# MLP's first product over two units at once, as fp32r halves, with the low half of the turned rows made by VectorE

## The chip, the cores and the metric

The kernel runs on one core of a Trainium2 chip. The metric is device time in microseconds of one execution. The engines are TensorE (PE; its weight loads are listed as PEld), VectorE (DVE), ScalarE (ACT), GpSimd (POOL) and SyncE (SP, which issues the DMAs).

## The reference

4096 tokens of 256 numbers go through two branches, whose results are multiplied and added to the input.

```python
xn = _layernorm(x)
s = _L0_attn_ref(xn, ...)        # linear attention with decay: 16 heads of 32, over chunks of 128 tokens here
g = _silu(_L0_ffn_ref(xn, ...))  # two layers of local attention and a gated MLP
x = x + s * g
```

One layer of the second branch, with DIM = 256, 8 heads of 64, windows of 128 tokens, and HID = 682:

```python
q, k, v = split(shift_token(x) @ wqkv)          # then l2norm, scales, rotary positions
x = x + local_attention(q, k, v) @ wo
h = layernorm(shift_token(x)) * lg + lb
a, g = split(h @ w1 + b1)                        # w1 is 256 x 1364: the MLP's first product
x = x + (a * gelu(g)) @ w2 + b2                  # the MLP's second product
```

All operands are float32.

## The kernel before

A *unit* is one window of 128 tokens in one of the two layers, so there are 64 units. One pass of the loop (an *iteration*) does four things for four different units: the projections of unit u, the local attention of the unit before it (a), the MLP of the one before that (m), and in layer 1 the end of unit f. The linear attention runs beside them, one chunk of 128 tokens in two iterations. An *odd* iteration makes its q, k and v (`one`) and its scores. An *even* iteration, the next one, makes its gate and output (`two`).

Nothing is scheduled by a program. Each engine has its own `body`, and its instructions stand in the order in which they are written there. Engines wait for each other on counters called `Steps`: `mlp_dve.at("ga", m)` is the count at which VectorE has done step `ga` of unit m. An instruction that waits holds up all behind it on its engine.

The names that matter here:

- A product written with `mm` is a float32 matmul, which shows in the trace as two instructions. One written with `mm3` cuts each operand into a high and a low fp32r half and does three products (low by high, high by low, high by high). The projections, `wo` and the linear attention's projections are already done in that way.
- `hT_n` is the turned, normalised row block of unit m: ScalarE makes it from PSUM with gain and offset. `hidden` multiplies it by `w1_s`, 12 blocks of 128 columns, of which the first six are the values and the last six the gates. TensorE puts four gates into bank 6, four values into bank 7, and the last two of each into bank 6.
- ScalarE's Gelu writes `gel` (L944 for the first four gates, L846 for the last two). VectorE's `gated` (L1279) and `hidden_tail` (L1132) write `hid`, value plus bias times Gelu.
- `mlp_out` multiplies `hid` by `w2_s`, and VectorE adds the residual (L1501).
- In an odd iteration VectorE's L1305 sums the squares of q and k, L1435 adds the shifted keys to the keys of the linear attention (`kadd`), L1243 makes the low halves of the turned q and k of the local attention (`qT`, `kT`), and L1111 and L1112 multiply the scores by the decay (`decay_scores`). POOL's L702 subtracts the row maximum, and its L727 scales the kept keys (`kkeep`), which `kadd` waits for.
- TensorE starts each iteration with the local scores `att_scores("a", ...)` (L1572).

## Time and profile before

| | before |
|---|---|
| time, median of 3 runs | 1954.19 us (1948.88 to 1954.39) |
| span of the profiled execution, first to last instruction | 1947.0 us |
| TensorE busy | 1897.5 us, 97% |
| VectorE busy | 1734.0 us, 89% |
| ScalarE busy | 1220.0 us, 63% |
| GpSimd busy | 1060.6 us, 54% |
| granted TensorE clock, mean | 0.998 of full speed |

The span is the only time that the profiled execution shows of itself; the median of the runs lies 7.2 us above it. A busy share is a mean over the span: it does not say which engine is waited for in which part of an iteration.

### The profile page before, as it was taken

To read this page: it belongs to the slowest core of one execution; us is meant where nothing else is said; L and a number is where in the kernel's file an instruction comes from. 1 tells how busy PE (TensorE), PEld (TensorE's weight loads), DVE (VectorE), ACT (ScalarE), POOL (GpSimd) and SP (SyncE) were. 2 spreads that over 40 slices of the span, in tenths; PEclk is the share of its full clock that TensorE was granted. 3 is DMA by queue.
4 is the path that set the end of the run, shared out by engine and by line. 5 is a ranking of instruction groups with operands and counts; after the bars stand their busy time and mean duration, and the time that the engine had idled before them with its cause. 6 is when DMAs were issued, how large, how long until landed. Compare 5 with 4: busy or idle time off the path is not lost.

```text
span 1947.0 us, 49031 instructions
## 1 busy us (share of the span) xinstructions
PE 1897.5 (97%) x15178; PEld 1634.0 (84%) x15178; DVE 1734.0 (89%) x5212; ACT 1220.0 (63%) x2926; POOL 1060.6 (54%) x1004
## 2 busy tenths in 40 slices
PE   5899999999999999999999999999999999999998
PEld 3788888888888888888788888888888888888887
DVE  6999899998899998899888899999899898999896
ACT  4565665666656666656666567666566666666664
POOL 3565655655556656556454565564554554564552
PEclk9999999999999999999999999999999999999999
DMA  5001000010000000000211111111111111111101
GB/s 205 24 28 31 22 27 27 24 32 25 27 24 26 28 30 23 26 30 22 66 63 44 44 34 43 35 32 30 40 35 40 38 32 30 40 35 35 41 24 34
DMA packets 81152, 72.76 MB, mean 37 GB/s; under 512 B 13484, under 2 KB 74344, under 8 KB 81096
## 3 DMA queue, kind: packets, MB, share of 16 engines
q1 hardware_dynamic: 81096, 72.05, 12.0%
q8 instruction: 31, 0.51, 0.1%
q14 instruction: 25, 0.20, 0.0%
HBM read 42.64 MB, written 16.78 MB: 31 GB/s over the span
## 4 chain that ended last, share of the span: by engine, by line
PE 63%; DVE 15%; issue 10%; ACT 5%; POOL 5%; DVEq 1%; DMA 1%; SPq 0%; POOLq 0%; ACTq 0%
PE bank L1525 37%; PE bank L1530 15%; PE bank L1537 9%; PE bank L1572 2%; POOL mix_work L727 2%; DVE prob L1048 1%; DVE rot L1447 1%; POOL k_carry L723 1%; DVE mix_work L1112 1%; DVE prob L1067 1%; ACT prob L824 1%; DVE mix_work L1111 1%; DVE hid L1279 1%; ACT prob L833 1%; ACT rot L912 1%
## 5 line engine op out<-in xcount | busy, mean ns | idle before, releaser
L1525 PE MATMUL bank<-hT_n,w_s 128*128 128x128 f32 x3072 | 399.6, 280 | 1.1 <-ACT hT_n L907 0.9
L1525 PEld LDWEIGHTS bank<-hT_n,w_s 128*128 128x128 f32 x3072 | 367.0, 191 | 28.6 <-issue 21.4
L824 ACT ACTIVATE prob<-prob,row_min 128x256 f32<-128x256 f32 x512 | 256.7, 504 | 177.6 <-DVE row_min L1048 176.1
L1530 PE MATMUL bank<-wqkv_s,xT 128*128 128x512 f32 x1152 | 316.3, 410 | 5.1 <-DVE xT L1248 1.9
L663 POOL TENSOR_TENSOR inv_norm<-sq_clip,half_neg 128x8 f32<-128x8 f32 x128 | 273.3, 2136 | 52.1 <-DVE sq_clip L1310 52.0
L1530 PEld LDWEIGHTS bank<-wqkv_s,xT 128*128 128x128 f32 x1152 | 205.9, 190 | 53.3 <-DVE wqkv_s L1225 3.7
L713 POOL TENSOR_TENSOR rot_other<-raw,rot_t 128x256 f32<-128x256 f32 x256 | 197.2, 800 | 82.4 <-ACT raw L793 82.4
L1048 DVE CUSTOM_DVE_ANT_0 prob<-bank,table,inv_norm 128x256 f32<-128x256 f32 x512 | 226.3, 479 | 3.2 <-issue 2.8
L1525 PE MATMUL bank<-w_s,hid 128*128 128x256 f32 x768 | 200.0, 384 | 0.0
L1067 DVE TENSOR_SCALAR prob<-prob,row_inv 128x256 f32<-128x256 f32 x384 | 159.0, 456 | 6.8
L793 ACT ACTIVATE pT<-bank 128x512 f32<-128x512 f32 x256 | 139.9, 607 | 30.2 <-PE bank L1537 30.1
L1537 PE MATMUL bank<-table,prob 128*128 128x128 f32 x1024 | 144.6, 274 | 1.5 <-DVE prob L1067 1.5
L1525 PEld LDWEIGHTS bank<-w_s,hid 128*128 128x128 f32 x768 | 131.2, 190 | 14.1 <-DVE hid L1279 0.2
L1572 PEld LDWEIGHTS bank<-kT,qT 64*128 64x128 f32 x1536 | 99.5, 186 | 49.4 <-issue 31.7
L1525 PE MATMUL bank<-pT,v_loc 128*64 128x128 f32 x2048 | 140.1, 279 | 0.8 <-ACT pT L793 0.7
L793 ACT ACTIVATE oT<-bank 128x256 fp32r<-128x256 f32 x128 | 50.3, 393 | 131.2 <-PE bank L1525 131.2
L1572 PE MATMUL bank<-kT,qT 64*128 64x256 f32 x1536 | 125.7, 296 | 4.0 <-DVE row_min L1048 3.6
L663 POOL TENSOR_TENSOR small_h<-small_h,half_neg 128x1 f32<-128x1 f32 x64 | 35.5, 555 | 171.9 <-DVE small_h L1292 171.9
L1537 PEld LDWEIGHTS bank<-table,prob 128*128 128x128 f32 x1024 | 119.9, 143 | 6.8 <-DVE prob L1067 2.0
L1525 PE MATMUL bank<-v_mix,mix_work 128*128 128x33 f32 x1024 | 124.8, 266 | 0.0
L1525 PEld LDWEIGHTS bank<-v_mix,mix_work 128*128 128x128 f32 x1024 | 124.5, 191 | 0.0
L1525 PEld LDWEIGHTS bank<-pT,v_loc 128*64 128x64 f32 x2048 | 109.2, 136 | 16.6 <-ACT pT L793 1.6
(180 smaller groups left out, 4314.4 us busy)
## 6 DMA issues: line engine op xcount, KB each, us to landing
k_prev<-k_carry SPq DMA_DIRECT2D x32, 224.0 KB, 2.5
x_s<-in_L_attn_x SPq DMA_DIRECT2D x32, 128.0 KB, 2.1
rot_s<-in_rotary SPq DMA_DIRECT2D x64, 64.0 KB, 2.0
rows_normalised<-xh SPq DMA_DIRECT2D x32, 128.0 KB, 1.7
y_n<-rows_normalised SPq DMA_DIRECT2D x32, 128.0 KB, 2.1
x_between_layers<-x SPq DMA_DIRECT2D x32, 128.0 KB, 1.7
s_between_passes<-s_out SPq DMA_DIRECT2D x32, 128.0 KB, 1.7
x_s<-x_between_layers SPq DMA_DIRECT2D x32, 128.0 KB, 2.1
```

Of the source, the lines that this page charges most:

```text
L663: return pool.tensor_tensor(out, in_, half_neg[:, 0:w], ALU.pow)
L713: ins = pool.tensor_tensor(o5[:, a, :, s, :], r5[:, a, :, 1 - s, :], rot_t[:, 2 + a, s, :].unsqueeze(1).to_broadcast([P, H, HD // 2]), ALU ...
L723: pool.tensor_tensor(k_carry[:, :].rearrange("p (h d) -> p h d", d=MD), k_h, k_smear[:, :].unsqueeze(2).to_broadcast([P, MH, MD]), ALU.mul ...
L727: pool.tensor_tensor(k_h, k_h, k_keep[:, :].unsqueeze(2).to_broadcast([P, MH, MD]), ALU.mult).then_inc(mix_pool.done("kkeep"), 1)
L793: return act.activation(out, in_, ACT.Copy)
L824: ins = act.activation(prob[:, h, :], prob[:, h, :], ACT.Exp, bias=row_min[:, c:c + 1], scale=-1.0, accum_out=row_sum[:, c:c + 1])
L1048: ins = dve.tensor_tensor_reduce(prob[:, h, :], b[:, j * 2 * P:(j + 1) * 2 * P], mask, inv_norm[:, a.parity, h:h + 1], 3e38, ALU.add, ALU.min,
L1067: ins = dve.tensor_scalar(prob[:, h, :], prob[:, h, :], row_inv[:, c:c + 1], None, ALU.mult)
L1525: return pe.matmul(out, lhsT, rhs, start=first, stop=last)
L1530: ins = pe.matmul(out, halved(left[:, a]), halved(right[:, b]), start=first and n == 0, stop=last and n == 2)
L1537: ins = pe.transpose(out[:, j * P:(j + 1) * P], part, ident)
L1572: ins = pe.matmul(banks[s][:, j * 2 * P:(j + 1) * 2 * P], halved(qT[rows, lo_q, h // 2, :]), halved(kT[rows, lo_k, h // 2, :, :].rearrange ...
```

## The change

The MLP no longer runs once per iteration on one unit. Units are taken in pairs (`pair_of`). The first product of a pair is done in an odd iteration, for 256 tokens at a time, and its second product in the even iteration that follows. The first product goes through `mm3`, so w1 is cut into halves at the start of each layer (`cut_w1`), and the turned rows `hT` have a high half, which ScalarE writes, and a low half, which VectorE makes in `low_hidden` as the difference of a full-width copy by ScalarE and the high half. Each of the three rounds of the first product fills one PSUM bank with two blocks of gates and another with two blocks of values, so a round waits for the readers of the round before. The last 42 gates and 42 values share one block of 128 columns. `x1b` moves to another place in GpSimd's order, several buffers are laid over others, and the ends of the units in layer 1 come two iterations later, so the loop runs two iterations longer.

```diff
+        def pair_of(i):
+            n = (i.low - 3) // 2 if i.c == 1 else (i.low - 4) // 2
+            return Chunk(i.k - 2 + i.c, n) if 0 <= n < PAIRS else None
...
 # ScalarE
-                    for c in range(DC):
-                        ins = act.activation(hT_n[:, c, :], mlp_bank[1][:, c * P:(c + 1) * P], ACT.Identity,
-                                             bias=offset[:, c:c + 1], scale=gain[:, c:c + 1])
+                for c in range(DC):
+                    act.activation(halved(hT[:, 0, c, :]), mlp_bank[1][:, c * PAIR:(c + 1) * PAIR], ACT.Identity,
+                                   bias=offset[:, c:c + 1], scale=gain[:, c:c + 1])
+                for c in range(DC):
+                    ins = act.activation(hT_full[:, c, :], mlp_bank[1][:, c * PAIR:(c + 1) * PAIR], ACT.Identity,
+                                         bias=offset[:, c:c + 1], scale=gain[:, c:c + 1])
...
 # VectorE
+            def gated(p, r):
+                bias = b1_cols(pair_layer(p))
+                dve.wait_ge(mlp_pe.sem, mlp_pe.at(f"a{r}", p))
+                dve.wait_ge(mlp_act.sem, mlp_act.at(f"g{r}", p))
+                for s in range(2):
+                    j = 2 * r + s
+                    part, b = (slice(0, P), mlp_bank[1]) if j < HB else (slice(0, TAIL), mlp_bank[0])
+                    ins = dve.scalar_tensor_tensor(hid[part, j, :], b[part, s * PAIR:(s + 1) * PAIR],
+                                                   bias[part, j:j + 1], gel[part, r % 2, s, :], ALU.add, ALU.mult)
+                ins.then_inc(mlp_dve.done(f"a{r}"), 1)
+            def low_hidden(p):
+                dve.wait_ge(mlp_act.sem, mlp_act.at("ht", p))
+                dve.tensor_tensor(halved(hT[:, 1]), hT_full, hT[:, 0], ALU.subtract).then_inc(mlp_dve.done("hl"), 1)
+            def second_sum(p):
+                dve.wait_ge(mlp_pe.sem, mlp_pe.at("w", p))
+                dve.wait_ge(att_pool.sem, att_pool.at("x1b", member(p, 1)))
...
+                dve.tensor_tensor(x2[:, :, :], mlp_bank[1][:, :].rearrange("p (c d) -> p c d", c=2), x1b[:, :, :], ALU.add)\
+                   .then_inc(mlp_dve.done("x"), 1)
...
 # TensorE
-                        ins = mm(b[:, (at + j) * P:(at + j + 1) * P], w1_s[:, c, (first + j) * P:(first + j + 1) * P],
-                                 hT_n[:, c, :], c == 0, c == DC - 1)
+                    ins = mm3(b[:, at * PAIR:(at + 1) * PAIR], w1_s[:, :, c, col:col + P], hT[:, :, c, :],
+                              c == 0, c == DC - 1)
...
+            def gates(p, r, y):
+                if r == 0:
...
+                    pe.wait_ge(mlp_dve.sem, mlp_dve.at("hl", p))
+                    if y is not None:
+                        pe.wait_ge(mix_act.sem, mix_act.at("gt", y))
+                else:
+                    pe.wait_ge(mlp_act.sem, mlp_act.at(f"g{r - 1}", p))
...
+            def values(p, r):
+                if r > 0:
+                    pe.wait_ge(mlp_dve.sem, mlp_dve.at(f"a{r - 1}", p))
...
```

On TensorE, the second half of an odd iteration stood as follows before, from the first turning of the linear attention's queries (`table,mix_work`) to the end of the iteration; `table,rot` is the turning of q and then of k for the local attention, and what stands in brackets are the counters waited for.

```order
L1537 MATMUL bank<-table,mix_work 128x128 [waits mix_dve,mix_act]
L1537 MATMUL bank<-table,rot 128x128 [waits proj_dve,proj_act]
L1537 MATMUL bank<-table,mix_work 128x128 [waits mix_dve]
L1530 MATMUL bank<-wo_s,oT 128x256 [waits att_dve]
L1525 MATMUL bank<-w_s,hid 128x256 [waits mlp_dve]
L1537 MATMUL bank<-table,rot 128x128 [waits proj_dve]
L1525 MATMUL bank<-qT_mix,kT_mix 128x128 [waits mix_act]
L1525 MATMUL bank<-w_s,hid 128x256 x2
```

The same stretch in the changed kernel:

```order
L1606 MATMUL bank<-table,mix_work 128x128 [waits mix_dve,mix_act]
L1599 MATMUL bank<-hT,w_s 128x256 [waits mlp_dve]
L1606 MATMUL bank<-table,rot 128x128 [waits proj_dve,proj_act]
L1606 MATMUL bank<-table,mix_work 128x128 [waits mix_dve]
L1599 MATMUL bank<-wo_s,oT 128x256 [waits att_dve]
L1599 MATMUL bank<-hT,w_s 128x256 [waits mlp_act]
L1606 MATMUL bank<-table,rot 128x128 [waits proj_dve]
L1599 MATMUL bank<-hT,w_s 128x256 [waits mlp_dve]
L1594 MATMUL bank<-qT_mix,kT_mix 128x128 [waits mix_act]
```

Three blocks of the first product now stand there: the second round of values ahead of the turning of q, and the third round of gates and of values on both sides of the turning of k. The first and the last of them wait for VectorE's `gated`. The second product is gone from the odd iteration.

On VectorE, the same part of an odd iteration, from `kadd` to the first multiplication by the decay, stood like this before:

```order
L1435 TENSOR_TENSOR mix_work<-mix_work,k_prev 128x512 [waits k_shifted,mix_pool]
L1236 TENSOR_TENSOR oT<-bank,oT 128x256 [waits att_act]
L1279 SCALAR_TENSOR_TENSOR hid<-bank,cols,gel 128x128 [waits mlp_act,mlp_pe]
L1279 SCALAR_TENSOR_TENSOR hid<-bank,cols,gel 128x128 x3
L1447 TENSOR_TENSOR rot<-rot,inv_norm 128x512 [waits proj_dve,proj_pool]
L1243 TENSOR_TENSOR qT<-bank,qT 128x512 [waits proj_act]
...
L1132 SCALAR_TENSOR_TENSOR hid<-bank,cols,gel 128x128 [waits mlp_act]
L1124 TENSOR_TENSOR x<-bank,xn 128x256 [waits att_pe]
L1243 TENSOR_TENSOR kT<-bank,kT 128x4x128 [waits proj_act]
...
L1111 TENSOR_TENSOR mix_work<-bank,table 128x256 [waits mix_pe]
```

And in the changed kernel:

```order
L1508 TENSOR_TENSOR mix_work<-mix_work,k_prev 128x512 [waits k_shifted,mix_pool]
L1194 SCALAR_TENSOR_TENSOR hid<-bank,cols,mix_work 128x256 [waits mlp_act,mlp_pe]
L1318 TENSOR_TENSOR oT<-bank,oT 128x256 [waits att_act]
L1520 TENSOR_TENSOR rot<-rot,inv_norm 128x512 [waits proj_dve,proj_pool]
L1325 TENSOR_TENSOR qT<-bank,qT 128x512 [waits proj_act]
...
L1194 SCALAR_TENSOR_TENSOR hid<-bank,cols,mix_work 128x256 [waits mlp_act,mlp_pe]
L1183 TENSOR_TENSOR x<-bank,xn 128x256 [waits att_pool,att_pe]
L1325 TENSOR_TENSOR kT<-bank,kT 128x4x128 [waits proj_act]
...
L1194 SCALAR_TENSOR_TENSOR hid<-bank,cols,mix_work 42x256
L1168 TENSOR_TENSOR mix_work<-bank,table 128x256 [waits mix_pe,mlp_dve]
```

The three rounds of `gated` stand at three places, each with two instructions of twice the width, and the last of them now stands ahead of the decay (`gel` lies in the part of `mix_work` that the decay writes).

## Rows read from the trace of the kernel before

**Rows 1.** The page, part 1: busy time of each engine.

```profile
PE 1897.5 (97%) x15178; PEld 1634.0 (84%) x15178; DVE 1734.0 (89%) x5212; ACT 1220.0 (63%) x2926; POOL 1060.6 (54%) x1004
```

**Rows 2.** Windows: an even and an odd iteration of layer 0, one of layer 1.

```profile
601.34:632.79 31.45, 30.98 (x243) 27.25 (x242) 28.38 (x91) 18.79 (x44) 15.61 (x15) 1.00 0.08 25
632.79:660.76 27.97, 27.91 (x233) 23.63 (x232) 25.53 (x77) 18.63 (x48) 18.26 (x19) 1.00 0.09 28
...
1434.94:1465.70 30.76, 30.72 (x245) 27.29 (x244) 27.54 (x85) 19.04 (x46) 14.08 (x12) 1.00 0.11 31
```

Columns of rows 2: stretch, its length, busy time of PE, PEld, DVE, ACT and POOL (instructions), granted clock, DMA share, GB/s.

**Rows 3.** Chain of waits in those two iterations: start, us, what it went through.

```profile
612.83 5.91 PE bank L1525 x58
...
641.79 0.46 ACT hT_n L907
...
650.13 1.99 POOL mix_work L727
```

**Rows 4.** Instruction groups of TensorE, whole span: busy us, mean ns, idle before.

```profile
L1525 PE MATMUL bank<-hT_n,w_s 128*128 128x128 f32 x3072 | 399.6, 280 | 1.1 <-ACT hT_n L907 0.9 <-ACT gel L944 0.2
...
L1525 PE MATMUL bank<-w_s,hid 128*128 128x256 f32 x768 | 200.0, 384 | 0.0
...
L1530 PE MATMUL bank<-wo_s,oT 128*128 128x256 f32 x768 | 107.2, 290 | 0.9 <-DVE oT L1236 0.9
```

**Rows 5.** Timeline of TensorE, odd iteration: start, us, instruction.

```profile
632.79 0.98 PE L1572 MATMUL bank<-kT,qT 64*128 64x256 f32 x12
...
642.97 1.95 PE L1525 MATMUL bank<-hT_n,w_s 128*128 128x128 f32 x16
...
653.48 0.60 PE L1537 MATMUL bank<-table,rot 128*128 128x128 f32 x4
...
654.33 1.66 PE L1530 MATMUL bank<-wo_s,oT 128*128 128x256 f32 x12
655.83 1.03 PE L1525 MATMUL bank<-w_s,hid 128*128 128x256 f32 x4
...
660.76 0.97 PE L1572 MATMUL bank<-kT,qT 64*128 64x256 f32 x12
```

**Rows 6.** Timeline of ScalarE, odd iteration.

```profile
641.45 0.80 ACT L907 ACTIVATE hT_n<-bank,cols 128x128 f32<-128x128 f32 x2
...
649.21 0.40 ACT L793 ACTIVATE oT<-bank 128x256 fp32r<-128x256 f32 x1
...
654.24 0.61 ACT L793 ACTIVATE qT<-bank 128x512 fp32r<-128x512 f32 x1
```

**Rows 7.** Timeline of VectorE, odd iteration.

```profile
643.67 1.21 DVE L1305 TENSOR_REDUCE sq_sum<-rot 128x16 f32<-128x1024 f32 x1
...
653.11 0.68 DVE L1435 TENSOR_TENSOR mix_work<-mix_work,k_prev 128x512 f32<-128x512 f32 x1
...
654.05 1.11 DVE L1279 SCALAR_TENSOR_TENSOR hid<-bank,cols,gel 128x128 f32<-128x128 f32 x4
...
656.18 0.68 DVE L1243 TENSOR_TENSOR qT<-bank,qT 128x512 fp32r<-128x512 f32 x1
...
658.40 0.68 DVE L1243 TENSOR_TENSOR kT<-bank,kT 128x512 fp32r<-128x512 f32 x1
...
659.32 0.41 DVE L1111 TENSOR_TENSOR mix_work<-bank,table 128x256 f32<-128x256 f32 x1
```

**Rows 8.** Timeline of VectorE, even iteration; in brackets idle time and its releaser.

```profile
618.38 0.42 DVE L1236 TENSOR_TENSOR oT<-bank,oT 128x256 fp32r<-128x256 f32 x1 [1.56 <-ACT oT L793]
...
624.17 1.31 DVE L1447 TENSOR_TENSOR rot<-rot,inv_norm 128x512 f32<-128x512 f32 x1
```

**Rows 9.** Timeline of GpSimd, one row in each of the two iterations.

```profile
623.87 1.06 POOL L751 TENSOR_TENSOR state<-state,table 128x528 f32<-128x528 f32 x1
...
642.76 1.96 POOL L702 TENSOR_TENSOR mix_work<-mix_work,qk_max 128x1024 f32<-128x1024 f32 x1 [1.41 <-DVE qk_max L1373]
```

More of the change, by code:

```diff
@@ L542, in body @@
                 mix, _, y = linear(i)
+                p = pair_of(i)
+                loads = i.back(4) if NW + 4 <= i.low < UNITS + 4 else None
                 if 2 <= i.low + 1 < NW:
@@ L977, in body @@
                         .then_inc(mix_act.done("kt"), 1)
+                if p is not None and i.c == 1:
+                    gates(p, 2)
                 if proj is not None:
@@ L1379, in body @@
                     scores("b1", a, att_bank[0])
+                if p is not None and i.c == 1:
+                    low_hidden(p)
                 if one is not None:
@@ L1428, in body @@
                     cut_wo(WO_CUT[i.low])
-                if m is not None and one is None:
-                    gated(m)
                 if one is not None:
@@ L1454, in body @@
                     gate_read(two)
-                if m is not None and one is None and i.low != UNITS:
-                    hidden_tail(m)
                 if u is not None:
@@ L1460, in body @@
                     norm1(nxt)
-                if m is not None and one is not None:
-                    hidden_tail(m)
+                if p is not None and i.c == 1:
+                    gated(p, 1)
                 if two is not None and i.low < UNITS:
@@ L1813, in body @@
                     state_sum(two, 1)
-                if m is not None and one is None and i.low != UNITS:
-                    mlp_out(m, 0, 2)
                 if one is not None:
```

381 lines of the change are left out of this document (212 added, 169 removed).

## The prediction

> **What bounds the kernel now.** I read the page's busy times first: TensorE is busy for 97% of the span, VectorE for 89% [rows 1]. By these shares alone every microsecond taken from TensorE would be a microsecond off the time. The share is a mean, so next come the windows of the two kinds of iteration [rows 2]. An even iteration takes 31.45 us, the odd one after it 27.97, 59.42 the pair. TensorE is without work for 0.47 us of the even one and 0.06 of the odd one. VectorE has 28.38 and 25.53 us of work in them. Then the chain of waits, in which I looked at what it goes through in each [rows 3]. In the even iteration it is TensorE's from the gate's product on (one piece of it is 5.91 us long). In the odd one it is not: it leaves TensorE after the start, runs through VectorE's scores, ScalarE's `hT_n`, GpSimd's `kkeep` and VectorE's rotary work, and ends on VectorE. TensorE is full in the odd iteration too, but a second chain is just as long there. So work taken from TensorE pays in the even iterations and not in the odd ones; and what the change puts on the other chain is paid for in the odd ones.
>
> **TensorE's work.** The first product took 399.6 us for 64 units, 12.49 a pair [rows 4]. Afterwards a pair takes 11 blocks of 2 x 3 fp32r products, 66 of 256 columns. `wo` is 768 of that shape for 107.2 us, 0.140 each, which gives 9.21. A pair saves 3.28 us, all pairs 105. In the even iteration the product of one unit goes (6.24 and 0.2 for two turnings) and the second product of one more unit comes (200.0 us by 64, 3.1): 3.3 us less. In the odd iteration 6.24 and 3.1 go and 9.21 and 0.2 come: nothing. If `wo`'s price were too low by a tenth, 0.9 a pair would be lost.
>
> **The odd iteration, on the other engines.** I count from its start, 632.79 [rows 5], and look where each step was and where it comes to stand.
>
> Low half. VectorE's place for it is ahead of L1305, which began at 10.88 [rows 7]. It is 512 columns wide with both operands in SBUF, like `kadd`, 0.68 us [rows 7]. So `hT` is whole at 11.6. TensorE came to this product at 10.18 [rows 5], now 0.2 later with two more turnings: it waits 1.2 us. What is queued behind is the local attention's first values and all that follows.
>
> Turned rows. ScalarE did two instructions of 128 columns in 0.80 us [rows 6] and will do four of 256. Were width free, four would take 1.6 (0.8 more); were the cost all width, 3.2 (2.4 more). Its 512-column copy takes 0.61 [rows 6] against 0.40 here, so 256 columns lie near 0.47, and I take 1.1 more. ScalarE ran without a gap from there to 649.21, so the turned probabilities, the exponentials and what VectorE and GpSimd make from them up to `kkeep` come later by up to that. I carry 0.9 to `kadd` (0.5 to 1.1, as one or another engine had a moment to spare). `kadd` began at 20.32 and ended with the next start at 20.93 [rows 7]; now 21.8.
>
> First round of `gated`. Four instructions of 128 columns took 1.03 start to start [rows 7]. Two of 256 have half the starts and the same width: between 0.5 and 1.0, I take 0.8. It ends at 22.6, and TensorE's second round of values waits for it, since it writes the bank that is read there. TensorE would be there at 21.0: from 11.6, add the two blocks (1.5 each, which is `wo`'s 654.33 to 655.83 for the same 12 instructions [rows 5]), and what stood between the first gates and the turning of q apart from the first product. So it waits 1.6 us.
>
> Turning of q. It stands behind that block: 22.7 + 1.5 = 24.2. ScalarE takes it up 0.64 later and copies for 0.60 [rows 5, 6], so VectorE's `qT` starts at 25.5, where it was at 23.39 [rows 7]: 2.1 late, and VectorE idles for it.
>
> Turning of k. TensorE goes on at 25.05 (0.85 for the turnings, 653.48 to 654.33 [rows 5]) with `wo`, 1.5, the third gates, 1.5, and the turning of k; ScalarE must do the Gelu of the third gates (0.8) ahead of the copy of k (0.6). VectorE's `kT` starts at about 29.6, where it was at 25.61 [rows 7]: 4.0 late.
>
> Third round. `gated` for round 2 (0.8) stands ahead of the decay. That began 0.92 after `kT` [rows 7], at 26.53; now at 31.3. The next iteration's scores write the bank that the decay reads, so TensorE cannot begin it before 32.0, where it was 27.97: **the odd iteration is 4.1 us longer**. VectorE begins the next one 4.4 late (4.8 less the residual, which moves to the even iteration; 256 columns like the decay's 0.41 [rows 7]).
>
> **The even iteration.** If TensorE sets it, it is 3.3 us shorter than before, counted from the scores that start it: 4.4 - 3.3, a pair of 1.1 more. If VectorE does, it has these gains until the output projection, which waits for its last low half: the 1.03 of the first `gated` and the idle 1.56 for ScalarE's `oT` [rows 8], 2.6 in all, and TensorE still has one group of the second product more behind it (0.9): 4.4 - 2.6 + 0.9, a pair of 2.7 more. VectorE's list is the longer one by this count, but some of its instructions there are stretched by GpSimd (below) and may fall otherwise; I take the middle, **1.9 us a pair**, 61 us over 32 pairs.
>
> **The ends.** The last pair has its two products alone at the end, 9.2 + 6.2 against 6.2 + 3.1 for one unit: 6 us. The cuts of w1 are 2816 columns each on VectorE, 3.7 us by `kadd`'s row, one of them in an iteration that has no MLP any more: 4 us. The moved DMAs (both windows stored after the second sum, the s and x loads two iterations later) have an iteration or more until their data is used, and I cost them at nothing; if the last unit's load and store are uncovered that is a few us more. The moved `x1b` is one GpSimd instruction, well ahead of its next need.
>
> **The sum.** 61 + 10 = 71 us on a span of 1947.0, so 2018 there. The runs' median lies 7.2 above the span, and I forecast **2025 us**.
>
> **Rivals.**
> (a) *TensorE sets the odd iteration after all* (faster). The chain through ScalarE and GpSimd has slack that I don't see, and only the low half's wait stays: 1.2 - 3.3, -2.1 a pair, 1954 - 67 + 10 = 1897. With no wait either it is 1859. It decides as soon as the wait of the second values is under half a microsecond. For it speaks that 97%; against it, the chain [rows 3].
> (b) *Gain and loss cancel*: the odd one is longer by the two waits alone (2.8), and the even one has the full 3.3: 1954 - 16 + 10 = 1948. The third round would have to be hidden.
> (c) *The low half is blocked by GpSimd.* L702 runs from 9.97 to 11.93 of the odd iteration [rows 9], over the new instruction. In the even one VectorE's L1447, 512 columns with two SBUF operands, took 1.31 us where it began 0.30 after a GpSimd instruction of 1.06 [rows 8, 9]; `kadd`, of the same width, took 0.68 [rows 7]. If the low half has to wait for L702 in that way, `hT` is whole at 12.6 and TensorE waits 1.1 longer; I hold that this is taken back at the second values, where it would wait anyway. If it is not, 1.1 a pair comes on top: 2060. The Trainium skill, "SBUF — State Buffer", section "Who interferes with whom", says that such an instruction and a GpSimd instruction that reads SBUF shut each other out for a whole instruction, the later one waiting. The two rows agree with it.
>
> **How the numbers follow.** My forecast 0.65, (a) 0.12 with one wait and 0.05 with none, (b) 0.08, (c) 0.10. The forecast's own range is 1980 to 2055: 1.1 to 2.7 a pair, and 0.4 of `kadd` either way. The range 1930 to 2060 leaves out (a). 0.3% of the time, 6 us, is about what a measurement of this kernel can tell from no change. Faster: (a) and a third of (b), 0.20; same 0.05; slower 0.75.
>
> **What would show it.** The first product about 290 us busy; TensorE with about 1 us of idle time at the first gates of each pair and 1.5 at its second values, released by VectorE; the scores of the even iteration released by the decay; odd iterations near 32 us, even ones near 29. It is wrong if the odd iterations stay under 29 us: then the second chain had slack. It is also wrong if the blocks of the first product take other than 1.5 us.

## The result and the profile after

| | before | after |
|---|---|---|
| time, median of 4 runs, us | 1951.99 (1948.88 to 1954.39) | 2067.41 (2066.61 to 2081.54) |
| ratio | | 1.0615 (1.0581 to 1.0649) |
| span of the profiled execution, us | 1947.0 | 2065.8 |
| granted TensorE clock, mean | 0.998 | 0.970 |

The change makes the kernel 6% slower: 118.8 us of span, where 71 were forecast. Part 1 of the page after, busy time of each engine, and from part 5 the two groups of the MLP:

```profile
PE 1862.6 (90%) x14218; PEld 1578.4 (76%) x14218; DVE 1763.8 (85%) x5023; ACT 1136.3 (55%) x2675; POOL 1058.6 (51%) x1005
...
L1599 PE MATMUL bank<-hT,w_s 128*128 128x256 f32 x2112 | 302.4, 293 | 80.8 <-DVE hT L1200 59.4
...
L1594 PE MATMUL bank<-w_s,hid 128*128 128x256 f32 x768 | 202.1, 387 | 1.3 <-DVE hid L1194 1.3
```

TensorE is no longer full: 97% became 90% [rows 1]. The first product fell from 399.6 to 302.4 us [rows 4], as it should, and now has 80.8 us of idle time in front of it. No engine is full in the mean, so the time is in waits. The windows of the changed kernel in layer 0 (columns as in rows 2): an odd iteration and the even one after it, both with stretches at a lower granted clock, then the next odd one and an earlier even one, both at full clock:

```profile
597.19:630.46 33.27, 29.55 (x241) 25.66 (x240) 27.11 (x77) 20.84 (x49) 19.28 (x19) 0.95 0.11 34
630.46:660.34 29.88, 29.59 (x204) 24.56 (x204) 27.46 (x85) 13.84 (x34) 14.79 (x14) 0.94 0.05 15
660.34:692.87 32.53, 28.30 (x241) 24.42 (x240) 27.08 (x77) 20.73 (x49) 19.73 (x19) 1.00 0.11 35
567.54:597.19 29.65, 28.41 (x204) 23.58 (x204) 27.25 (x85) 13.84 (x34) 14.55 (x14) 1.00 0.05 15
```

The odd iteration grew from 27.97 to 32.53 us [rows 2]; TensorE has 28.30 us of work in it and 4.2 of idle time. The even one fell from 31.45 to 29.65, or to 29.88 where the clock was lower. TensorE's timeline of the odd iteration (start, us, instruction, and in brackets the idle time before it and what ended it):

```profile
672.87 1.69 PE L1599 MATMUL bank<-hT,w_s 128*128 128x256 f32 x12 [1.97 <-DVE hT L1200]
...
683.01 1.68 PE L1599 MATMUL bank<-hT,w_s 128*128 128x256 f32 x12 [0.50 <-DVE hid L1194]
...
688.25 0.60 PE L1606 MATMUL bank<-table,rot 128*128 128x128 f32 x4
...
691.29 0.43 PE L1606 MATMUL bank<-table,xn 128*128 128x128 f32 x2 [0.62 <-DVE xn L1076]
692.87 0.54 PE L1641 MATMUL bank<-kT,qT 64*128 64x256 f32 x2 [1.15 <-DVE mix_work L1169]
```

VectorE in the same iteration, and under it the GpSimd instruction that lies over the low half:

```profile
671.23 1.58 DVE L1200 TENSOR_TENSOR hT<-gate_go,hT 128x512 fp32r<-128x512 f32 x1
...
681.49 0.69 DVE L1508 TENSOR_TENSOR mix_work<-mix_work,k_prev 128x512 f32<-128x512 f32 x1
682.09 0.86 DVE L1194 SCALAR_TENSOR_TENSOR hid<-bank,cols,mix_work 128x256 f32<-128x256 f32 x2
...
685.80 0.69 DVE L1325 TENSOR_TENSOR qT<-bank,qT 128x512 fp32r<-128x512 f32 x1 [1.48 <-ACT qT L831]
...
690.15 0.69 DVE L1325 TENSOR_TENSOR kT<-bank,kT 128x512 fp32r<-128x512 f32 x1 [1.67 <-ACT kT L831]
...
691.08 0.86 DVE L1194 SCALAR_TENSOR_TENSOR hid<-bank,cols,mix_work 128x256 f32<-128x256 f32 x2
692.06 0.42 DVE L1168 TENSOR_TENSOR mix_work<-bank,table 128x256 f32<-128x256 f32 x1
```

```profile
670.31 1.95 POOL L733 TENSOR_TENSOR mix_work<-mix_work,qk_max 128x1024 f32<-128x1024 f32 x1 [1.42 <-DVE qk_max L1446]
```

The chain is the one that was forecast, place for place. Counted from the iteration's start (forecast in brackets): kadd 21.15 (a delay of 0.83; 0.9), second values 22.67 (22.7), qT 25.46 (25.5), kT 29.81 (29.6), decay 31.72 (31.3), next scores 32.53 (32.0). Only the low half is off: 1.58 us where 0.68 was taken, under GpSimd's subtraction, so that TensorE waits 1.97 at the first gates and then only 0.50 at the second values.

In the even iteration the moved `x1b` stands ahead of GpSimd's `k_carry`. Under that lies VectorE's rotary sum (L1500, 1024 columns with both operands in SBUF). The low half `oT` for the output projection stands behind the rotary sum, and TensorE waits for it. GpSimd, VectorE and TensorE in the even iteration at full clock:

```profile
584.21 1.11 POOL L775 TENSOR_TENSOR x1b<-x,b_s 128x256 f32<-128x256 f32 x1
585.28 1.26 POOL L787 TENSOR_TENSOR k_carry<-k_carry,gate_go 128x512 f32<-128x512 f32 x1
...
585.41 2.22 DVE L1500 TENSOR_TENSOR rot<-rot,rot_other 128x1024 f32<-128x1024 f32 x1
...
589.25 0.41 DVE L1318 TENSOR_TENSOR oT<-bank,oT 128x256 fp32r<-128x256 f32 x1
...
591.97 0.93 DVE L1160 TENSOR_TENSOR state<-bank,state 32x66 f32<-32x66 f32 x4 [1.12 <-POOL state L795]
...
589.71 1.68 PE L1599 MATMUL bank<-wo_s,oT 128*128 128x256 f32 x12 [0.77 <-DVE oT L1318]
```

VectorE also waits 1.12 us for GpSimd's scaling of the state, behind all that; e6 below tells the two waits apart.

And the last pair, which stands alone at the end of TensorE's timeline:

```profile
2037.16 0.63 PE L1606 MATMUL bank<-table,h_n 128*128 128x128 f32 x4 [1.16 <-DVE x1b L1208]
2040.53 9.61 PE L1599 MATMUL bank<-hT,w_s 128*128 128x256 f32 x66 [2.75 <-DVE hT L1200]
2051.45 5.45 PE L1594 MATMUL bank<-w_s,hid 128*128 128x256 f32 x24 [1.31 <-DVE hid L1194]
```

The same stretch of the kernel before, with its last unit:

```profile
1932.95 0.41 PE L1537 MATMUL bank<-table,h_n 128*128 128x128 f32 x2
1934.26 5.62 PE L1525 MATMUL bank<-hT_n,w_s 128*128 128x128 f32 x48 [0.90 <-ACT hT_n L907]
1939.72 2.76 PE L1525 MATMUL bank<-w_s,hid 128*128 128x256 f32 x12
```

### The profile page after: what moved, and what is told of

It is laid out like the page before. It is cut to its first block, busy times and chain, and to the rows that moved or that the text cites. A ratio compares the mean times of both kernels' runs of the same rounds, so it can differ in the third digit from the quotient of the medians.

```text
span 2065.8 us, 46178 instructions
## 1 busy us (share of the span) xinstructions
PE 1862.6 (90%) x14218; PEld 1578.4 (76%) x14218; DVE 1763.8 (85%) x5023; ACT 1136.3 (55%) x2675; POOL 1058.6 (51%) x1005
## 4 chain that ended last, share of the span: by engine, by line
issue 27%; PE 27%; DVE 18%; POOL 16%; ACT 10%; POOLq 1%; DVEq 1%; DMA 0%; SPq 0%; ACTq 0%
PE bank L1599 13%; PE bank L1594 10%; PE bank L1606 3%; POOL gate_go L789 3%; POOL rot_other L744 2%; POOL inv_norm L693 2%; POOL x1b L775 2%; DVE prob L1124 2%; POOL k_carry L787 1%; ACT prob L862 1%; ACT gate_go L897 1%; ACT prob L871 1%; DVE prob L1105 1%; DVE hid L1194 1%; POOL small_h L693 1%
## 5 line engine op out<-in xcount | busy, mean ns | idle before, releaser
L1599 PE MATMUL bank<-hT,w_s 128*128 128x256 f32 x2112 | 302.4, 293 | 80.8 <-DVE hT L1200 59.4
L1599 PEld LDWEIGHTS bank<-hT,w_s 128*128 128x128 f32 x2112 | 273.1, 194 | 102.8 <-DVE hT L1200 66.5
L1599 PE MATMUL bank<-wqkv_s,xT 128*128 128x512 f32 x1152 | 336.6, 430 | 13.0 <-DVE xT L1330 9.1
L693 POOL TENSOR_TENSOR inv_norm<-sq_clip,half_neg 128x8 f32<-128x8 f32 x128 | 255.9, 2000 | 88.7 <-DVE sq_clip L1382 82.4
L1599 PEld LDWEIGHTS bank<-wqkv_s,xT 128*128 128x128 f32 x1152 | 219.0, 202 | 67.6 <-DVE xT L1330 13.6
L1641 PE MATMUL bank<-kT,qT 64*128 64x256 f32 x1536 | 134.7, 311 | 38.8 <-DVE mix_work L1169 37.5
L1124 DVE TENSOR_SCALAR prob<-prob,row_inv 128x256 f32<-128x256 f32 x384 | 149.3, 430 | 6.8
L1594 PE MATMUL bank<-pT,v_loc 128*64 128x128 f32 x2048 | 148.7, 290 | 0.7 <-ACT pT L831 0.7
L1500 DVE TENSOR_TENSOR rot<-rot,rot_other 128x1024 f32<-128x1024 f32 x64 | 128.1, 2002 | 1.8
L909 ACT ACTIVATE mix_work<-bank,cols 128x256 f32<-128x256 f32 x192 | 84.0, 475 | 77.4 <-PE bank L1599 76.6
```

The costliest lines, as they stand in the source:

```text
L693: return pool.tensor_tensor(out, in_, half_neg[:, 0:w], ALU.pow)
L909: ins = act.activation(gel[out, r % 2, s, :], mlp_bank[0][part, s * PAIR:(s + 1) * PAIR], ACT.Gelu, bias=bias[part, HC + j:HC + j + 1])
L1124: ins = dve.tensor_scalar(prob[:, h, :], prob[:, h, :], row_inv[:, c:c + 1], None, ALU.mult)
L1500: dve.tensor_tensor(rot[:, :], rot[:, :], rot_other[:, :], ALU.add)\
L1594: return pe.matmul(out, lhsT, rhs, start=first, stop=last)
L1599: ins = pe.matmul(out, halved(left[:, a]), halved(right[:, b]), start=first and n == 0, stop=last and n == 2)
```

## The experiments

All runs, with the mean length of a pair of iterations in each layer. I took it from TensorE's timeline of the profiled execution, start to start of the first local scores, over 12 pairs of layer 0 (from the fifth iteration that has scores on) and 12 of layer 1 (the last ones), so that the start, the turn of layers and the end stay out. Each ratio is against runs of the kernel before that were made beside that run; their median lay between 1951.99 and 1954.90 us, so two times of the table can differ by 3 us for that alone.

| run | time, us | ratio to before (95%) | pair, layer 0 | pair, layer 1 |
|---|---|---|---|---|
| before | 1951.99 | | 59.49 | 58.99 |
| after | 2067.41 | 1.0615 (1.0581 to 1.0649) | 62.53 | 62.46 |
| e1_values_late | 2058.66 | 1.0550 (1.0529 to 1.0572) | 62.56 | 61.55 |
| e2_decay_first | 2065.88 | 1.0586 (1.0565 to 1.0607) | 62.14 | 62.13 |
| e3_k_first | 2042.00 | 1.0475 (1.0447 to 1.0502) | 61.38 | 61.48 |
| e4_three_moves | 2036.36 | 1.0440 (1.0415 to 1.0464) | 61.33 | 61.57 |
| e5_rows_early | 2091.61 | 1.0694 (1.0663 to 1.0725) | 63.13 | 62.97 |
| e10_rows_early_xh_late | 2088.30 | 1.0699 (1.0670 to 1.0728) | 62.78 | 62.84 |
| e6_x1b_late | 2046.14 | 1.0483 (1.0449 to 1.0516) | 61.46 | 61.60 |
| e11_low_from_psum | 2051.32 | 1.0489 (1.0469 to 1.0510) | 61.40 | 61.55 |
| e14_wait_filled | 2067.69 | 1.0592 (1.0570 to 1.0614) | 62.26 | 62.39 |
| e7_moves_and_rows | 2014.53 | 1.0306 (1.0273 to 1.0339) | 60.44 | 60.79 |
| e8_all_moves | 1994.08 | 1.0215 (1.0187 to 1.0243) | 59.77 | 60.10 |
| e9_fewer_waits | 1984.05 | 1.0162 (1.0143 to 1.0181) | 58.70 | 60.34 |
| e12_all_and_psum | 1974.13 | 1.0104 (1.0086 to 1.0121) | 57.97 | 59.95 |
| e13_end_split | 2031.62 | 1.0405 (1.0384 to 1.0425) | 57.98 | 63.97 |
| e15_store_late | 1949.39 | 0.9986 (0.9977 to 0.9996) | 57.96 | 58.27 |

Theory A is the prediction's: the odd iteration is set by what stands on VectorE between kadd and the decay. Its rivals: the low half's wait sets it (C), or only the sum of VectorE's work does (D).

**e1_values_late: the second values behind the turning of q.**

```diff
-                if hidden_pair is not None:
-                    values(p, 1)
                 if u is not None:
                     turn_q(u)
...
                         .then_inc(mix_pe.done("kt"), 1)
+                if hidden_pair is not None:
+                    values(p, 1)
```

> Only TensorE's order differs from the changed kernel: the second round of values stands behind the turning of q and of the linear attention's keys. Theory A (the odd iteration is set on VectorE by what stands between kadd and the decay: the turnings of q and k and the third gated): qT comes about 1.8 us earlier, but kT still stands behind the third gates, so the decay comes only as much earlier as TensorE's wait at the second values was long, 0.5 us a pair in layer 0 and 1.2 in layer 1: about 2040 us (2025 to 2055). Theory B (the late turning of q alone is what counts): the 2.1 us of qT are all given back, about 2000. Theory C (the odd iteration's loss comes from the low half's wait, ahead of all this): no change, 2067.

VectorE, an odd iteration of layer 0 (from 599.03):

```profile
623.25 0.69 DVE L1325 TENSOR_TENSOR qT<-bank,qT 128x512 fp32r<-128x512 f32 x1 [0.23 <-ACT qT L831]
...
628.70 0.69 DVE L1325 TENSOR_TENSOR kT<-bank,kT 128x512 fp32r<-128x512 f32 x1 [2.68 <-ACT kT L831]
```

qT came at 24.22 and not 25.46, but kT at 29.67 and not 29.81: VectorE now waits 2.68 us there in place of 1.67. So the late turning of q, forecast as 2.1 us, cost nothing of its own (rival B is out). In layer 0 nothing is left of the gain (its odd iterations take 32.39 us at full clock, but 33.90 where it is lower), in layer 1 0.9 us a pair: less than theory A said (2025 to 2055).

**e2_decay_first: the third gated behind the decay.** Its Gelu lies in `rot_other`, which is dead by then.

```diff
-                if p is not None and i.c == 1:
-                    gated(p, 2)
...
                     decay_scores(one, 2)
...
                     decay_scores(one, 3)
+                if p is not None and i.c == 1:
+                    gated(p, 2)
```

> The third round's Gelu goes into a buffer of its own (the part of the rotary product that is dead by then), so VectorE multiplies by the decay first and does the third gated behind it. Theory A (the third gated stands in the way of the decay, and the next scores wait for the decay): the decay comes 0.9 us earlier and the 0.86 us of gated fall where VectorE waited for the next scores, so a pair is 0.9 shorter: about 2038 us. Theory D (VectorE's whole list sets the pair, so its order does not matter): no change, 2060 to 2070.

Windows of an even and an odd iteration:

```profile
631.37:661.68 30.31, 28.63 (x205) 23.77 (x206) 27.90 (x87) 14.64 (x35) 14.47 (x14) 1.00 0.06 19
661.68:693.34 31.66, 28.29 (x242) 24.41 (x241) 26.33 (x75) 19.93 (x48) 19.77 (x19) 1.00 0.10 31
```

The odd one is 0.87 us shorter, the even one 0.4 to 0.7 longer: most of `gated` only changed place, since VectorE's order decides the even iteration of the changed kernel too. The time is the one that D named, and A's 2038 did not come; that order matters all the same, e3 shows.

**e3_k_first: the turning of k ahead of the third gates.** ScalarE's copy of kT goes ahead of the third Gelu as well.

```diff
+                if u is not None:
+                    turn_k(u)
                 if hidden_pair is not None:
                     gates(p, 2, y)
...
-                if u is not None:
-                    turn_k(u)
```

> The turning of k on TensorE stands ahead of the third gates, and ScalarE copies kT ahead of the third Gelu. Theory A: kT comes about 1.5 us or more earlier; the decay still stands behind the third gated, which waits for the third values, so it comes 0.5 to 1.0 earlier: 2035 to 2050 us. Theory B' (the late turning of k alone is what counts): the 1.7 us that VectorE waits at kT are given back, about 2010. Theory C: no change.

25 us less: of the three moves this is the one that carries. In an odd iteration at full clock (31.40 us) the decay starts at 30.59 and not at 31.72; VectorE does not wait at kT any more, but 0.55 us at the third `gated`. As theory A says.

**e4_three_moves: all three, and the linear attention's scores ahead of the third gates.**

```diff
                 if u is not None:
                     turn_k(u)
+                if one is not None:
+                    pe.wait_ge(mix_act.sem, mix_act.at("kt", one))
+                    pe.wait_ge(mix_act.sem, mix_act.at("qt", one))
+                    mix_scores(one)
                 if hidden_pair is not None:
                     gates(p, 2, y)
```

> The three moves of the other runs together, and the linear attention's scores ahead of the third gates on TensorE: nothing of the third round stands ahead of the decay any more. Theory A: VectorE waits neither at qT nor at kT for long, the decay comes about 3 us earlier, the odd iteration is near 29.5 us, the even one as it was: 2067 less 90, about 1975 us (1955 to 2000). Theory C (the low half's wait at the first gates sets it): under 1 us a pair, 2035 or more. Theory D (VectorE's list): under 0.5 a pair, 2050 or more.

```profile
557.10:587.63 30.53, 28.45 (x205) 23.64 (x204) 27.36 (x85) 15.07 (x37) 14.44 (x14) 1.00 0.06 19
587.63:618.20 30.57, 28.15 (x241) 24.37 (x241) 26.99 (x76) 19.38 (x46) 19.83 (x19) 1.00 0.11 32
```

The windows show why 1975 did not come: the odd iteration fell to 30.57, and there TensorE itself sets it, with 28.15 us of work, 1.96 of waiting for the low half and 0.46 for the copy of v; the even one rose to 30.53, since the third `gated` lies in it. Two chains are equally long, and each fix uncovers the next.

**e5_rows_early: the low half ahead of GpSimd's subtraction.** TensorE turns the rows ahead of the second projection, ScalarE copies them ahead of the weighing of a1.

```diff
                     dve.tensor_reduce(qk_max[:, :], heads(qk), AX_X, ALU.max).then_inc(mix_dve.done("max"), 1)
+                if p is not None and i.c == 1:
+                    low_hidden(p)
...
                     scores("b1", a, att_bank[0])
-                if p is not None and i.c == 1:
-                    low_hidden(p)
```

> Against the changed kernel only the making of the turned rows moves: TensorE turns them ahead of the second projection of the local attention, ScalarE writes both copies ahead of the weighing of a1, and VectorE makes the low half right behind the row maxima, so that it begins ahead of GpSimd's subtraction and not under it. All theories: the low half takes about 0.7 us in place of 1.58, and TensorE's wait at the first gates falls from about 2 us to 0.5 or less. Theory A (the low half's wait is taken back at the second values, since VectorE's chain sets the odd iteration): the wait appears at the second values, and the time stays at 2050 to 2070 us. Theory C (it sets the odd iteration): 2 us a pair are given back, about 2003 us.

VectorE, and TensorE's second values, in an odd iteration (from 609.08):

```profile
618.88 0.68 DVE L1200 TENSOR_TENSOR hT<-gate_go,hT 128x512 fp32r<-128x512 f32 x1
619.48 2.01 DVE L1091 TENSOR_SCALAR xh<-xn,small_x 128x256 f32<-128x256 f32 x1
```

```profile
631.86 1.68 PE L1599 MATMUL bank<-hT,w_s 128*128 128x256 f32 x12 [1.94 <-DVE hid L1194]
```

The low half takes 0.68, so the 1.58 were blocking; the first gates start without a wait. But the wait comes back at the second values, 1.94 in place of 0.50, as theory A said, and C is excluded for the changed kernel's order. The block went over to the next instruction, xh: 2.01 us. The Trainium skill, "SBUF — State Buffer", section "Who interferes with whom", says that a `tensor_scalar` from SBUF to SBUF can take both port pairs, and is then shut out as well; the row agrees. What nobody expected is that the run is 24 us slower than the changed kernel.

**e10_rows_early_xh_late: the same, with xh behind the squares and v.**

```diff
-                if 1 <= i.low < NW:
+                if 1 <= i.low < NW and one is None:
                     norm3(u)
...
                                       ALU.add).then_inc(mix_dve.done("v"), 1)
+                    if 1 <= i.low < NW:
+                        norm3(u)
```

> The changed kernel with the early turned rows (2091.6 us by itself) and, besides, the xh of an odd iteration behind the squares and v, so that neither it nor the low half stands on VectorE while GpSimd subtracts. Theory P (the early rows cost time because the blocking only went over to xh, 2 us, and with it to all scores behind it): the loss goes, 2045 to 2068 us. Theory Q (it costs time because ScalarE weighs a1 and squares later): no change against 2091.6.

No change: it was not xh (theory P falls). kadd stands at 21.04 us, 0.1 from where it was, since ScalarE is without a gap up to there. The odd iterations are of two kinds: 32.4 us at a granted clock of 1.00, and about 34.0 at a lower one, behind the 1.94 us wait. Between the starts that the table takes, the slow ones alone make the loss, as far as the rows show (0.3 and 0.4 us a pair); that was not tried by itself.

**e6_x1b_late: x1b behind the scaling of the state, in even iterations.**

```diff
-                    pool.tensor_tensor(x1b[:, m.parity, :], x1[:, m.parity, :], b2_s[:, :],
-                                       ALU.add).then_inc(att_pool.done("x1b"), 1)
+                if i.c == 1:
+                    add_b2()
...
                                        ALU.mult).then_inc(state_pool.done("sdec"), 1)
+                if i.c == 0:
+                    add_b2()
```

`add_b2` is the block that stood there, as a function.

> Against the changed kernel only GpSimd's x1b moves in the even iterations, back behind the scaling of the state (there it was in front of the gate). VectorE waits about 1.0 us for that scaling in an even iteration. Theory V (VectorE sets the even iteration): up to 1.0 us a pair, about 2035 us (2030 to 2050). Theory T (TensorE's work, some of it at half clock, sets the even iteration): no change, 2060 to 2070.

```profile
565.17:594.14 28.97, 28.47 (x205) 23.59 (x205) 26.66 (x85) 13.85 (x34) 14.54 (x14) 1.00 0.05 16
```

GpSimd, VectorE and TensorE in the same iteration (at full clock, like 567.54 to 597.19 above):

```profile
581.83 1.65 POOL L792 TENSOR_TENSOR k_carry<-k_carry,gate_go 128x512 f32<-128x512 f32 x1
...
583.02 1.54 DVE L1507 TENSOR_TENSOR rot<-rot,rot_other 128x1024 f32<-128x1024 f32 x1
...
586.65 1.69 PE L1606 MATMUL bank<-wo_s,oT 128*128 128x256 f32 x12
...
588.91 0.93 DVE L1167 TENSOR_TENSOR state<-bank,state 32x66 f32<-32x66 f32 x4 [0.95 <-POOL state L800]
```

The even iteration is 0.8 us shorter in both layers and the time 21 us less, as theory V had it. But the wait that the expectation named is still there: 0.95 us for the scaling of the state, where it was 1.12. What changed lies ahead of it. Counted from the iteration's start, GpSimd's `k_carry` now ends at 18.31 us and not at 19.00, with no `x1b` in front. VectorE's rotary sum begins at the same place (17.86 and 17.87) and ends 1.1 us behind `k_carry` in both kernels, so it takes 1.54 and not 2.22 (1.56 in the kernel before, at 620.82). The low half of `oT` comes 0.7 earlier, and TensorE's wait of 0.77 us for it is gone: 29.65 us at full clock became 28.97, of which TensorE works 28.47. So with `x1b` moved back it is TensorE that sets the even iteration. A pair of layer 0 gains 1.07 us: 0.68 in this way, and the rest because its iterations all ran at full clock here. One GpSimd instruction that the prediction costed at nothing was a fifth of the whole loss.

**e11_low_from_psum: ScalarE writes the high half alone.** VectorE makes the low half from PSUM; the offset goes into b1, once a layer.

```diff
-                dve.tensor_tensor(halved(hT[:, 1]), hT_full, hT[:, 0], ALU.subtract)
+                for c in range(DC):
+                    dve.scalar_tensor_tensor(halved(hT[:, 1, c, :]), mlp_bank[1][:, c * PAIR:(c + 1) * PAIR],
+                                             gain[:, c:c + 1], hT[:, 0, c, :], ALU.mult, ALU.subtract)
```

> Against the changed kernel only the turned rows' making differs: the offset of the normalisation is folded into b1 once a layer (44 small products on TensorE, an estimate of 5 to 9 us a layer from the 0.12 us of an instruction of 33 columns), ScalarE writes the high half alone (two instructions of about 0.5 in place of four), and VectorE makes the low half straight from PSUM, two instructions of 256 columns, 0.84 us. Theory S (ScalarE's 1.1 us of more work set what comes up to kadd, and GpSimd's subtraction blocks an instruction with two SBUF operands but not one that reads PSUM): the low half takes 0.85 us although it lies under the subtraction, kadd comes 0.8 to 1.0 us earlier, a pair is 0.9 shorter: 2067 less 29 and 10 to 18 more for the folding, 2045 to 2057 us, and the odd iteration 31.6 in place of 32.5. Theory R (the loss sits behind kadd, on TensorE's and VectorE's order): odd iteration unchanged, 2067 to 2085.

VectorE, and GpSimd, in an odd iteration (from 601.11):

```profile
611.99 0.87 DVE L1200 SCALAR_TENSOR_TENSOR hT<-bank,cols,hT 128x256 fp32r<-128x256 f32 x2
...
621.37 0.68 DVE L1514 TENSOR_TENSOR mix_work<-mix_work,k_prev 128x512 f32<-128x512 f32 x1
```

```profile
611.07 1.95 POOL L734 TENSOR_TENSOR mix_work<-mix_work,qk_max 128x1024 f32<-128x1024 f32 x1 [1.41 <-DVE qk_max L1452]
```

Two instructions with one operand in SBUF take 0.87 us in the middle of the subtraction, and are not blocked. The same section of the Trainium skill says that a VectorE instruction with at most one SBUF input, outside the two-port modes, does not contend with GpSimd; the row agrees. kadd stands at 20.26 and not at 21.15, where it was before the change (20.32), and the odd iteration takes 31.6. In e10 VectorE was free of the block and kadd stayed, so it is ScalarE's 1.1 us that are on the path, worth 0.9 an odd iteration, as the prediction had it. The two iterations with the folding are 5 and 7 us longer.

**e14_wait_filled: 12 products more, ahead of the wait for the low half.** They are of w1's halves with themselves, and their result is not used.

```diff
+                    for n in range(2):
+                        hidden_x(mlp_bank[0], n)
                     pe.wait_ge(mlp_dve.sem, mlp_dve.at("hl", p))
```

> The changed kernel with 12 products of the same shape, whose result is overwritten, ahead of TensorE's wait for the low half: they take 1.5 to 1.6 us and so fill most of the 1.97 us of idle time there, and nothing else is moved. If the half-clock stretches behind that wait cost time: the odd iterations of 33.3 us become 32.5 and the mean granted clock rises from 0.970, 4 to 12 us less than 2067. If they cost nothing, or the waits at the end of the odd iteration (1.15 and 0.62 us) are what lowers the clock: 2065 to 2072.

The odd iterations of 33.3 us are gone (all of layer 0 take 32.5), a pair is 0.27 us shorter in layer 0 and 0.07 in layer 1, and the time is the same. The half clock behind this one wait is a small part of the loss.

**e7, e8, e9, e12, e13, e15: the moves put together.** e7 is e4 with e5's early rows.

> The three moves and the scores ahead of the third gates (which gave 2036) and the early turned rows together. In that run the odd iteration was TensorE's own: 28.15 us of work, 1.96 of waiting for the low half, 0.46 for the copy of v. Theory C' (with VectorE's chain out of the way the low half's wait sets the odd iteration): 1.5 to 2.0 us a pair, 1972 to 1990 us. Theory A' (VectorE's chain is as long again): 2020 or more.

e8 adds e6's x1b, and turns the next rows ahead of the third values:

```diff
+                if u_next is not None and one is not None:
+                    turn_x(u_next)
                 if hidden_pair is not None:
                     values(p, 2)
```

> All of that, and x1b behind the scaling of the state, and the next rows turned on TensorE ahead of the third values. Takes from VectorE in an even iteration its waits of 1.12 us for the scaled state and 1.34 for the rows. If VectorE sets the even iteration (30.55 us in the run with the three moves, 27.4 of them work): 1 to 2.4 us a pair less than the run without them, near 1930 us (1905 to 1950), faster than the kernel before. If the time goes elsewhere: 1960 or more.

e9 adds e10's late xh, ScalarE's copy of the next rows ahead of the third Gelu, the scaling of the state ahead of a root on GpSimd, and the third `gated` in the even iteration:

```diff
                     scores("a1", a, att_bank[1])
+                if p is not None and i.c == 0:
+                    gated(p, 2)
...
                     decay_scores(one, 3)
-                if p is not None and i.c == 1:
-                    gated(p, 2)
```

> The run with all moves, and four more: the xh of an odd iteration (it took 2.01 us there, blocked by GpSimd's subtraction) goes behind the squares and v; ScalarE copies the next rows ahead of the third Gelu (VectorE waited 1.36 us for them); the third gated goes into the even iteration, behind the scores of a1; GpSimd scales the state ahead of the rotary root (VectorE waited 0.94 us). Theory V (order and blocking on VectorE and ScalarE are what the change lost to, TensorE's own work is 28.2 and 28.4 us in the two iterations): a pair of 59.8 comes down to 57.5 to 58.5 us, 1918 to 1950 us, which is less than the kernel before. If the chain through ScalarE's exponentials and GpSimd's kept keys sets the odd iteration whatever VectorE does: 1965 to 1980.

e12 adds e11's low half, and in layer 1 moves the end of a unit on VectorE and the scaling of the state on GpSimd:

```diff
-                if f is not None:
+                if f is not None and one is None:
                     finish_u(f)
-                    if one is None:
-                        finish_out(f)
+                    finish_out(f)
```

> The run with fewer waits (1984 us; a pair takes 58.7 us in layer 0 and 60.3 in layer 1), with the low half from PSUM as in the other run of this call, and in layer 1 the end of a unit later on VectorE in odd iterations and the scaling of the state where it was. Theory S: the odd iteration gains 0.5 to 1.0 us in both layers, layer 1 another 0.5: pairs of 58.0 and 59.2, 1984 less 32, plus 10 to 18 for the folding: 1960 to 1972 us, still above the kernel before. Theory T (TensorE's own order and work set both iterations by now): no gain, 1990 to 2000.

e13 splits that end further, its first step behind the norm of k and the rest ahead of the next rows, has x1b of the odd iteration behind `k_dec`, and folds the offset earlier:

```diff
+                if f is not None and one is not None:
+                    finish_us(f)
+                    finish_out(f)
                 if u_next is not None and one is not None:
                     low_turned_x(u_next)
```

> The run with everything (1974 us), with two edits. In odd iterations of layer 1 the end of a unit is split on VectorE: its first step behind the scaling of k, the rest ahead of the next rows, where VectorE waits 0.82 us; before, all of it stood in front of the rotary work, and TensorE waited 0.50 and 1.27 us behind that. And the folding of the offset for layer 0 stands in iteration 1, where TensorE has room. Theory L (the end of a unit on VectorE's chain is what layer 1 loses beyond layer 0): its odd iteration falls from 30.66 to 29.2 to 29.7 us, 16 to 23 us, and the folding gives 3 to 5: 1946 to 1956 us, level with the kernel before or a little below. Theory M (layer 1's odd iteration is set elsewhere): 1968 to 1972.

e15 is e13 with SyncE's store of the finished unit, and the next loads that stand behind it, behind the shifts of the attention's rows in odd iterations:

```diff
                         sp.dma_start(x1_shift[0:1, 1 - q, :], last).then_inc(shifted[1 - q], 16)
+                if i.c == 1:
+                    finished()
```

> The run with the split end (2031.6 us), and in odd iterations SyncE's store of the finished unit and the loads behind it stand behind the DMAs that shift the rows of the attention, not in front of them. If that order is the whole of the 35.2 us of layer 1's even iterations: these fall back to 29.3 or less, the odd ones stay at 29.0, and the time is 1974 less 26 for layer 1 and 5 for the folding: 1942 to 1952 us, below the kernel before. If something else was late as well: 1960 or more.

e7, e8 and e9 gave less than was expected (2014.5, 1994.1, 1984.1), e12 missed its range by 2 us (1974.1), and e15 came out inside it. With the three moves in, the early rows gain 22 us; alone they had lost 24: a wait that is taken away pays only when the chain beside it is gone. e13 brought layer 1's odd iteration from 30.66 to 29.03 (theory L) and lost 57 us all the same, in the even one (its window, SyncE and VectorE):

```profile
1324.68:1358.39 33.71, 31.53 (x205) 26.36 (x204) 26.55 (x81) 15.86 (x39) 14.01 (x12) 0.90 0.16 47
...
1324.98 0.36 SPq L626 DMA_DIRECT2D out<-xh  x1
...
1327.88 1.41 SPq L649 DMA_DIRECT2D x_shift<-x  x2
...
1330.43 0.29 DVE L1389 BATCH_NORM_STATS2 stats_h<-x 128x6 f32<-128x128 f32 x1 [2.34 <-DMA x_shift<-x]
```

The later end held SyncE's store, and behind it in SyncE's order stood the DMAs that the last row waits for. The wait is 2.3 us. More than that came from the clock behind it: granted 0.90 in this iteration, where TensorE is busy for 31.53 us with work that takes it 28.34 in e15. With the store behind the shifts (e15) the even iteration is back (an odd one, then an even one):

```profile
1280.78:1309.80 29.02, 28.42 (x243) 24.36 (x242) 26.08 (x72) 18.12 (x45) 17.80 (x17) 1.00 0.09 26
1309.80:1339.02 29.22, 28.34 (x207) 23.60 (x206) 26.80 (x81) 16.09 (x39) 13.52 (x12) 1.00 0.16 46
```

e15 takes 1949.39 us, 0.14% under the kernel before and less than a measurement of this kernel can tell from no change. Its pairs are 1.5 and 0.7 us shorter than before, 36 us over 32; the start, the turn of layers and the end give nearly all of it back.

## Why the prediction came out as it did

Direction, place and chain were right. Two terms of the sum failed: one that was put at nothing, and one that was too small. The time came out 12 us above the forecast's own range (1980 to 2055) and 7 above the wider one.

- **What bounds it.** Right: the odd iteration by the second chain, where TensorE's saving pays nothing. TensorE's own saving came, 302.4 us for the first product where 290 were forecast.
- **Low half.** Rival (c)'s mechanism is what happened (1.58 us, GpSimd's subtraction over it), and e5 shows it. Its price was not added, since the wait was taken back at the second values, as the prediction held.
- **Turned rows, kadd, turnings of q and k, third `gated`.** Each came within 0.5 us of its forecast place, and the odd iteration of layer 0 grew by 4.56 us (4.1). e3 and e11 show what carries it: at full clock the turning of k behind the third gates gives 1.13 us back, ScalarE's copies 0.89. e1 shows that the turning of q does not.
- **The even iteration: the step that failed first.** The moved `x1b`, "one GpSimd instruction, well ahead of its next need", was costed at nothing. Its own need was late, but `k_carry` stood behind it on GpSimd, `k_carry` held up VectorE's rotary sum, and TensorE waited 0.77 us for what comes behind that. With `x1b` moved back (e6) the 31 pairs up to the last odd iteration are 23.9 us shorter, what they got back from the clock included.
- **The middle of the two bounds.** "I take the middle, 1.9 us a pair" was sound where `x1b` is out of the way: in e6 a pair loses 1.97 us in layer 0 and 2.61 in layer 1. That layer 0 comes so near is partly luck: its odd iteration grew by 4.45 us in the mean (4.1), and its even one fell by 2.46, where 1.9 a pair means 2.2. The changed kernel's 3.04 and 3.47 lie above both bounds (1.1 and 2.7), since neither has `x1b` in it.
- **The ends: the other step.** "The last pair has its two products alone at the end ... 6 us" was 19.4: by so much the span behind the start of the last odd iteration grew (68.5 to 87.9). The last pair alone took 10.2, worked out from the two stretches above (19.7 and 9.5 us): 6.7 of products as forecast, the rest waits for its own low half and `gated`, which no other work covers. 4.4 came behind the last product, where 4.5 us became 8.9: one buffer takes two units in turn, and VectorE waits 2.30 us for the load of the last. That was named, "a few us more", and left out of the sum. 4.8 lie in the last two full iterations. The cuts of w1 took VectorE 3.09 and 3.16 us (3.7 forecast); what they cost of the time was not measured by itself.
- **The sum**, worked out: 98.1 for the 31 pairs, the cuts of w1 among them, 19.4 for the end, 1.3 at the start: 118.8. Forecast were 61 and 4 for the first, 6 for the second and nothing for the third: 71. Of the 47.8 us between them `x1b` is 23.9, the end 13.4, the rest of the pairs 9.2 and the start 1.3.
- **The clock.** An estimate of its share, from the lengths of iterations at either level: with those at full clock alone a pair of the changed kernel would take 62.15 us in layer 0 and 62.11 in layer 1, where it took 62.53 and 62.46. That is some 11 us over 31 pairs. e14 bounds it by experiment only for the wait at the first gates.

e12's separate edits were not run one by one.

## What to carry to other kernels

Where two engines' bounds for a stretch lie close, work that is taken from one of them pays little: each fix uncovers the other. A step that is moved is paid by what stands behind it on its queue: x1b on GpSimd (21 us) and the store on SyncE (57 us in e13) had no hurry themselves, and both delayed VectorE. For such a step, look at what stands behind it, and at what that in turn holds up on another engine, before putting it at nothing. The wait that a profile shows need not be the one that counts: the wait for the scaled state stayed when the time fell. And a unit made twice as large doubles what stands uncovered at the end, with its waits.

## What the runs showed of the hardware

- A block by GpSimd went to whichever VectorE instruction came under it: the low half 1.58 us (0.68 without it), or, with that moved ahead, xh of 256 columns 2.01 us. The rotary sum took 2.22 or 1.54 us by how late GpSimd's `k_carry` ended. Reading PSUM instead took the low half out of the block at the same place (0.87 for two).
- TensorE ran stretches at its lower level (1.2 in place of 2.4 GHz) behind waits of 1.1 to 2 us, though it had been busy for 29.55 us of the 33.27 of the iteration before. Windows of the changed kernel over the first `wqkv_s,xT` product of an iteration: of the even one at 630.46, behind a wait of 1.15 us, and of the odd one before it:

```profile
631.62:634.48 2.86, 2.85 (x6) 1.82 (x6) 2.86 (x12) 1.09 (x4) 0.00 (x0) 0.50 0.01 2
598.10:599.69 1.59, 1.59 (x8) 1.04 (x6) 1.41 (x8) 0.39 (x1) 0.56 (x1) 1.00 0.42 124
```

The granted clock is 0.50 and 1.00, and the six instructions take 2.86 and 1.59 us. It does not follow each wait: behind 1.97 us at 672.87 the first gates took 1.69.
